# Attention with a routed feed-forward: the sums of the probabilities partly added on GpSimd, Newton chains on GpSimd, all attention steps written out

**Profile.** The page is one execution under the profiler, slowest core; times in us unless marked ns, Lnnn a source line. Parts: engine busy times, 40 slices in busy tenths (PEclk is TensorE's granted clock), DMA queues, the critical chain, the costliest instruction groups (busy, mean ns, idle before and its releaser), DMA issues. The chain is left out here.

```text
span 2052.4 us, 38515 instructions
## 1 busy us (share of the span) xinstructions
PE 1856.9 (90%) x10720; PEld 1046.9 (51%) x10721; DVE 1448.5 (71%) x3607; ACT 1186.4 (58%) x2044; POOL 494.9 (24%) x419
## 2 busy tenths in 40 slices
PE   0599999999999999999999999998389898998987
PEld 0244444444444444444444444443267777776775
DVE  6577777867767877786786877773566666666665
ACT  1066676666756757666676666665255555555554
POOL 1000000000000000000000000000257777777776
PEclk9999999999999999999999999999599999999999
DMA  3887788787877968878787796864268777877784
GB/s 105 119 149 157 131 176 153 138 166 149 160 126 149 185 134 156 171 119 167 148 162 146 127 193 95 172 137 140 75 117 157 137 146 141 156 144 130 143 143 70
DMA packets 173119, 292.06 MB, mean 142 GB/s; under 512 B 37982, under 2 KB 42078, under 8 KB 172944
## 3 DMA queue, kind: packets, MB, share of 16 engines
q1 hardware_dynamic: 140016, 222.26, 54.9%
q0 software_dynamic: 32928, 67.68, 19.0%
HBM read 127.09 MB, written 71.63 MB: 97 GB/s over the span
## 5 line engine op out<-in xcount | busy, mean ns | idle before, releaser
L948 DVE TENSOR_REDUCE mx<-bank 128x1 f32<-128x512 f32 x1024 | 686.9, 685 | 261.8 <-PE bank L735 256.4
L639 ACT ACTIVATE prob<-bank 128x512 f32<-128x512 f32 x1024 | 593.2, 595 | 418.8 <-PE bank L723 418.1
L723 PE MATMUL bank<-stB,stA 100*128 100x512 f32 x1024 | 481.1, 472 | 20.6 <-issue 20.5
L735 PE MATMUL bank<-stA,stB 98*128 98x512 f32 x1024 | 420.8, 413 | 24.6 <-DMA stA<-regrouped_then_w 20.3
L723 PEld LDWEIGHTS bank<-stB,stA 100*128 100x128 f32 x1024 | 195.3, 191 | 308.5 <-ACT prob L639 158.7
L593 POOL TENSOR_TENSOR hold<-ones 128x1 f32<-128x1 f32 x16 | 3.1, 193 | 1210.9 <-PE bank L710 1177.2
L696 PE MATMUL bank<-prob,ones 128*32 128x512 f32 x2048 | 276.4, 612 | 0.0
L696 PE MATMUL bank<-prob,vin 128*32 128x512 f32 x2048 | 272.7, 604 | 0.0
L1146 PE MATMUL bankb<-w_hi,gelu_parts 128*128 x576 | 199.2, 406 | 47.0 <-issue 40.7
L1214 POOL DMA_INDIRECT out_dram<-yout,scatter_ids x144 | 227.5, 1580 | 52.9 <-issue 52.3
L1184 POOL DMA_INDIRECT rows_in<-xn_rows,gather_ids x152 | 180.8, 1190 | 236.2 <-DVE rows_in L1395 195.1
(11 more groups left out here) (184 smaller groups left out, 2133.4 us busy)
## 6 DMA issues: line engine op xcount, KB each, us to landing
stB<-regrouped_then_w SPq DMA_DIRECT2D x192, 256.0 KB, 4.5
stA<-regrouped_then_w SPq DMA_DIRECT2D x192, 256.0 KB, 7.2
x_k_then_w<-in_x_dram SPq DMA_DIRECT2D x16, 1024.0 KB, 8.4
x_k_then_w<-in_ctx_dram SPq DMA_DIRECT2D x16, 1024.0 KB, 12.2
vin<-in_ctx_dram SPq DMA_DIRECT2D x16, 1024.0 KB, 13.5
xres<-in_x_dram SPq DMA_DIRECT2D x16, 1024.0 KB, 8.7
out_dram<-xres SPq DMA_DIRECT2D x16, 1024.0 KB, 10.1
xn_rows<-xn SPq DMA_DIRECT2D x64, 256.0 KB, 6.1
```

What stands on the lines that cost most here:

```text
L639: act.activation(prob[:, u % 2, j, :], psS[j % 2][:, :], ACT.Exp).then_inc(s_exp, 1)
L723: pe.matmul(psS[j % 2][:, :], stA[0:100, g, j, kt * P:(kt + 1) * P], stB[0:100, g, j, :], start=True, stop=True).then_inc(s_qk, 1)
L735: pe.matmul(psM[s % 2][:, :], stB[0:98, g, j, i * P:(i + 1) * P], stA[0:98, g, j, :], start=True, stop=True).then_inc(s_m, 1)
L948: dve.tensor_reduce(mx[:, s // 4, s % 4:s % 4 + 1], psM[s % 2][:, :], AX.X, ALU.max).then_inc(s_mx, 1)
```

**Old kernel.**

| what | value |
| --- | --- |
| median of 3 runs | 2056.38 us (2055.45 to 2057.36) |
| the profiled execution's own time | 2054.78 us |
| its span in the trace | 2052.4 us |
| TensorE busy | 1856.9 us (90%) |
| VectorE busy | 1448.5 us (71%) |
| ScalarE busy | 1186.4 us (58%) |
| GpSimd busy | 494.9 us (24%) |
| products of probabilities with ones, busy | 276.4 us |
| products of probabilities with values, busy | 272.7 us |
| maxima on VectorE, busy | 686.9 us |

**Task.**

```python
x = x + tanh(g_xattn) * attention(ctx, layernorm(x), b, seq_len)
x = x + tanh(g_ffn) * experts(layernorm(x), w1, b1, w2, b2, centroids, w_route)

# attention: keys and values are the halves of ctx, queries the normalised x
logits  = einsum('bhqd,bhkd->bhqk', Q * dh**-0.5, K) + b + mask(seq_len)
weights = softmax(logits)
out     = einsum('bhqk,bhkd->bhqd', weights, V)

# experts: cosine score plus route score, softmax over the two best of 8
logits = x_norm @ c_norm.T + x @ w_route.T
gates  = top2_softmax(logits)
out    = sum_e gates[e] * (gelu(x @ w1[e] + b1[e]) @ w2[e] + b2[e])
```

**Modification.**

- The buffer of probabilities holds all four key blocks of a group. When the exponentials of a head are there, GpSimd adds the second and the third key block to the first, head by head: eight adds of 128x512 a step. TensorE then multiplies only the added block and the fourth with ones, in the next step, into a bank that is now one of those taken in turns (an eighth kind, SM).
- The chains of small operations that make the inverse square roots of both layer norms (a first guess and three Newton steps) move from VectorE to GpSimd.
- The bank that held the softmax sums now holds the maxima, the routing logits and their sums.
- All steps are written out instead of a loop with a body of eight.
- Buffers of the copied sums, outputs and normalised rows go from two to one, several lie in the space that the second expert weights take later, and some of the small work is moved by a slot or more.

```diff
-TURNS = [("TQ", 3), ("MT", 1), ("TK", 3), ("DT", -1), ("OT", -1), ("XT", -5), ("LG", -5)]
+TURNS = [("TQ", 3), ("SM", -1), ("TK", 3), ("MT", 1), ("DT", -1), ("OT", -1), ("XT", -5), ("LG", -5)]
...
-            prob = sb("prob", [P, 2, HG, S])
-            attT = sb("attT", [P, 2, S])
-            sumT = sb("sumT", [P, 2, S])
+            prob = sb("prob", [P, NT, HG, S])
...
+            psS, psM, psT, psO = banks[0:2], banks[2:4], banks[4:6], banks[6]
+            mx = banks[7][:, 0:NT * HG].rearrange("p (i h) -> p i h", h=HG)
+            logit = banks[7][:, 64:64 + NT * E].rearrange("p (i e) -> p i e", e=E)
+            chosen = banks[7][:, 128:128 + NT * E].rearrange("p (i e) -> p i e", e=E)
+            gsum = banks[7][:, 192:192 + NT]
...
-                for n in range(FIRST, 8):
-                    step(Step(None, n, G))
-                with eng.Fori(1, G // STEPS_IN_BODY - 1) as rnd:
-                    for l in range(STEPS_IN_BODY):
-                        step(Step(rnd, l, G))
-                for n in range(G - STEPS_IN_BODY, G + LAST):
+                for n in range(FIRST, G + LAST):
...
+            def prob_of(st, off, u):
+                return prob[:, u if u >= 2 else (st.l + off + u) % 2, :, :]
...
+                def regroup_k(st):
+                    kpar = ((st.l + 4) // 4) % 2
+                    if st.on(3):
+                        i, before = turn_of(st, "TK")
+                        pool.wait_ge(s_turn[i], before + 1)
+                    pool.wait_ge(s_k[kpar], st.bpair(16, 4, 16))
+                    pool.tensor_copy(kg[:, :, :].rearrange("p i (g c h) -> p (i g) h c", g=NG, h=HG),
+                                     kin[:, kpar, :, :].rearrange("p i (g h c) -> p (i g) h c", g=NG, h=HG)).then_inc(s_kg, 1)
+                def query_scale(st):
+                    b = (st.l + 4) // 4
+                    par = b % 2
+                    c = lambda k: b * LN1 + k
+                    pool.wait_ge(s_stat, 8 * (b + 1))
+                    if b >= 2:
+                        pool.wait_ge(s_xg, b - 1)
+                    pool.tensor_scalar(varx[:, :], mv[:, :, 1], LN_EPS, None, ALU.add).then_inc(s_ln1, 1)
+                    pool.tensor_scalar(shift[:, par, :], mv[:, :, 0], -1.0, None, ALU.mult).then_inc(s_ln1, 1)
+                    rsqrt(pool, rstd[:, par, :], varx2[:, :], varx[:, :], s_ln1, lambda k: c(2 + k))
+                    pool.wait_ge(s_ln1, c(2 + RSQRT_STEPS))
+                    pool.tensor_scalar(rstd[:, par, :], rstd[:, par, :], live[:, b:b + 1], float(DH) ** -0.5,
+                                       ALU.mult, ALU.mult).then_inc(s_ln1, 1)
+                    pool.wait_ge(s_ln1, c(3 + RSQRT_STEPS))
+                    pool.tensor_tensor(shift[:, par, :], shift[:, par, :], rstd[:, par, :], ALU.mult).then_inc(s_ln1, 1)
+                def row_scale(st):
+                    b = (st.l - 5) // 4
+                    c = lambda k: b * LN2 + k
+                    pool.wait_ge(s_rows, NT * (b + 1))
+                    if b >= 1:
+                        pool.wait_ge(s_xn2, NT * b)
+                        pool.wait_ge(s_inv, b)
+                    pool.tensor_scalar(varb[:, 0:NT], mvb[:, :, 1], LN_EPS, None, ALU.add).then_inc(s_ln2, 1)
+                    pool.tensor_copy(varb[:, NT:2 * NT], mvb[:, :, 1]).then_inc(s_ln2, 1)
+                    pool.tensor_scalar(shift2[:, :], mvb[:, :, 0], -1.0, None, ALU.mult).then_inc(s_ln2, 1)
+                    rsqrt(pool, rsb[:, :], rst[:, :], varb[:, :], s_ln2, lambda k: c(3 + k))
+                    pool.wait_ge(s_ln2, c(ROW_READY - 1))
+                    pool.tensor_tensor(shift2[:, :], shift2[:, :], rsb[:, 0:NT], ALU.mult).then_inc(s_ln2, 1)
+                    pool.tensor_tensor(nrm[:, 0, :], varb[:, NT:2 * NT], rsb[:, NT:2 * NT], ALU.mult).then_inc(s_ln2, 1)
+                    pool.wait_ge(s_ln2, c(LN2 - 2))
+                    pool.tensor_tensor(nrm[:, 1, :], nrm[:, 0, :], rsb[:, 0:NT], ALU.mult).then_inc(s_ln2, 1)
+                    pool.wait_ge(s_ln2, c(LN2 - 1))
+                    pool.tensor_scalar(nrm[:, 1, :], nrm[:, 1, :], float(D) ** 0.5, NORM_EPS, ALU.mult, ALU.max).then_inc(s_ln2, 1)
                 def step(st):
                     if st.g() == 0 and st.on(4):
-                        kpar = ((st.l + 4) // 4) % 2
-                        if st.on(3):
-                            i, before = turn_of(st, "TK")
-                            pool.wait_ge(s_turn[i], before + 1)
-                        pool.wait_ge(s_k[kpar], st.bpair(16, 4, 16))
-                        pool.tensor_tensor(hold[:, 6 + kpar:7 + kpar], ones[:, 0:1], ones[:, 0:1], ALU.add)
-                        pool.tensor_copy(kg[:, :, :].rearrange("p i (g c h) -> p (i g) h c", g=NG, h=HG),
-                                         kin[:, kpar, :, :].rearrange("p i (g h c) -> p (i g) h c", g=NG, h=HG)).then_inc(s_kg, 1)
+                        query_scale(st)
+                        regroup_k(st)
+                    if st.g() == 1 and st.on(-5):
+                        row_scale(st)
+                    if st.on(0):
+                        first, more, then = [prob_of(st, 0, u) for u in range(3)]
+                        pool.wait_ge(s_pv, st.count(PV, 0, 1))
+                        for j in range(HG):
+                            pool.wait_ge(s_exp, st.count(16, 0, HG + j + 1))
+                            pool.tensor_tensor(first[:, j, :], first[:, j, :], more[:, j, :], ALU.add).then_inc(s_acc, 1)
+                        for j in range(HG):
+                            pool.wait_ge(s_exp, st.count(16, 0, 2 * HG + j + 1))
+                            pool.wait_ge(s_acc, st.count(ADDS, 0, j + 1))
+                            pool.tensor_tensor(first[:, j, :], first[:, j, :], then[:, j, :], ALU.add).then_inc(s_acc, 1)
                 all_steps(pool, step)
...
-                            if j == 0 and (u >= 2 or st.rnd is not None or st.l >= 1):
-                                act.wait_ge(s_pv, st.count(8, 0, 2 * u - 2))
+                            if j == 0 and st.l >= 1:
+                                act.wait_ge(s_pv, st.count(PV, -1, (2, 1, 3, NT)[u]))
+                                if u in (0, 2):
+                                    act.wait_ge(s_acc, st.count(ADDS, -1, ADDS if u else HG))
+                                else:
+                                    i, before = turn_of(st, "SM")
+                                    act.wait_ge(s_turn[i], before + 1)
                             act.wait_ge(s_qk, st.count(16, 0, s + 1))
-                            act.activation(prob[:, u % 2, j, :], psS[j % 2][:, :], ACT.Exp).then_inc(s_exp, 1)
+                            act.activation(prob_of(st, 0, u)[:, j, :], psS[j % 2][:, :], ACT.Exp).then_inc(s_exp, 1)
...
+                        if s == 2 and st.on(-1):
+                            act.wait_ge(s_pv, st.count(PV, -1, NT))
+                            if st.l >= 2:
+                                b, before = turn_of(st, "OT", -1)
                                 act.wait_ge(s_turn[b], before + 1)
-                            act.activation(dst[:, (st.l + 1) % 2, :], src[:, :], ACT.Copy).then_inc(s_out, 1)
+                            act.activation(attT[:, :], psO[:, :], ACT.Copy).then_inc(s_out, 1)
+                        if s == 3 and st.on(-1):
+                            if st.l >= 2:
+                                b, before = turn_of(st, "DT", -1)
+                                act.wait_ge(s_turn[b], before + 1)
+                            bank, took = take_turn(act, st, "SM")
+                            act.activation(sumT[:, :], bank[:, :], ACT.Copy).then_inc(took, 1)
...
+                def values(st, off, u):
+                    kt, g, p = NT - 1 - u, st.g(off), prob_of(st, off, u)
                     vpar = ((st.l + off) // 4) % 2
-                    if not values:
-                        pe.wait_ge(s_exp, st.count(16, off, 4 * u + 4))
+                    pe.wait_ge(s_exp, st.count(16, off, HG * u + HG))
                     if u == 0:
-                        if values:
-                            pe.wait_ge(s_v[vpar], st.bpair(16, off, 16))
-                        if st.rnd is not None or st.l + off >= 1:
-                            pe.wait_ge(s_out, st.count(2, off, 0 if values else -1))
-                    bank = psO if values else psD
+                        pe.wait_ge(s_v[vpar], st.bpair(16, off, 16))
+                        if st.l + off >= 1:
+                            pe.wait_ge(s_out, st.count(1, off, 0))
                     for j in range(HG):
                         c0 = (HG * g + j) * DH
-                        lhs = vin[:, vpar, kt, c0:c0 + DH] if values else ones[:, 0:DH]
-                        last = pe.matmul(bank[DH * j:DH * (j + 1), :], lhs, prob[:, u % 2, j, :],
+                        last = pe.matmul(psO[DH * j:DH * (j + 1), :], vin[:, vpar, kt, c0:c0 + DH], p[:, j, :],
```

(134 more changed lines are left out.)

190 lines of the change are left out of this document (59 added, 131 removed).

**Effect.** Faster: a run takes 5.5% less time than it did.

The changed kernel takes 1942.11 us (1940.64 to 1944.13, 4 runs) against 2055.99 us before: a ratio of 0.9446 with a 95% interval of 0.9429 to 0.9462, or 114 us less. The time lies within the predicted range, 8 us under the predicted 1950.

What follows compares the result with a forecast made beforehand. TensorE was taken to set the attention's pace, busy 195.9 of 200 us. From 2056 us, 128 came off for halved ones-products and 24 went back for bursts: about 1952; predicted 1950 us, range 1915 to 2000.

Steps and rivals of the forecast that it cites:

- 104 us net: Whole kernel: 128 us saved on ones-products less 24 us given back in bursts, 2056 - 128 + 24 = about 1952 us.
- What the blocks of ones cost TensorE: Attention, TensorE: four blocks a step become two at 1.00 us each, saving 2.0 us a step, 128 us over 64 steps.
- What is given back in bursts: Attention: TensorE waits when VectorE has two long operations in a row; 0.3 to 0.5 us a step, 20 to 30 us.
- Writing the steps out should bring little: Attention loop: writing out its steps was expected to bring little; no size was given.
- GpSimd's price: Attention, GpSimd: eight 512-wide adds at 1.3 us, 10.4 us; with other work some 14 us of a 19 us step.
- the slower outcome with adds of 2.0 us: GpSimd needs 20 us a step, holding up exponentials and sums at 21.5: about 2080 us; slower given 0.05.
- The Newton chains as off the path: VectorE in attention: loses some 40 operations of about 0.16 us per four steps, 1.6 us a step, off the path.

**Why the prediction was right, and where its steps were not.**

The time was right: 1950 us forecast, 1942.11 measured. The main cause of the gain is the one it named. TensorE sets the pace of the attention, and it multiplies two blocks of probabilities with ones in a step where it multiplied four. With four blocks put back into the changed kernel (each of its two multiplied twice) it took 2051.51 us, 109 us more. The second cause is the loop: the kernel before, with its attention steps only written out, took 2026.27 us, 30 us less than before.

That the number came within 8 us is in part luck. The sum had 104 us net for all but the loop, and nothing for the loop. From the written-out kernel to the changed one it is 84 us, and the 30 of the loop more than made up for the 20 that were missing.

In what follows a step is the work for four heads of one batch, 64 in all, and a slot is one of its 16 parts, each with one product of logits on TensorE. What went right and wrong, point by point:

- **What the blocks of ones cost TensorE** was put at 2.0 us a step, two blocks of 1.00. It is more. By the starts of its products, a step takes 20.42 us in the kernel before when written out; the changed kernel has 18.94, of which about 1.0 is waiting. The work in a step therefore shrank by some 2.5 us. Most of that is the blocks: four that stood singly between other products added 1.0 to 1.1 us to their slots each, and the run of sixteen instructions that replaced them adds 1.97. The rest lies in the new order of the other products and is not shown singly.
- **What is given back in bursts**, TensorE's waits for a bank of maxima when VectorE has two long operations in a row, was put at 0.3 to 0.5 us a step. All waits together are about 1.0, two to three times as much. Of that the idle column of TensorE shows only 0.4; the rest shows in slots with the same work before and after. The mechanism is there: with the scaling of the outputs and the addition to the residual on VectorE cut to an eighth the step fell by 0.38 us, to 18.56, and the attention by 22 us. What the prediction left out is ScalarE, behind whose longer operations the exponentials stand. With its normalising of the rows and the copy of their transpose cut likewise the step fell by 0.13. By the trace its normalising of the queries holds exponentials up too, in one step of four (TensorE then waits 0.9 us, and 0.6 with those two cut), and so does its copy of the turned maxima in each step (0.2 us), but no run took these away. The net, 1.5 us a step or 95 us in 64 steps, came near the forecast 104 since both terms were too small.
- **"Writing the steps out should bring little"** is the step that failed; it had no term. Between two rounds of the loop TensorE was idle for 4.1 us, five times, and in the 8 us from its next product on the granted clock was 0.61 to 0.79, a mean of time at 1.2 GHz and at 2.4. Of the 30 us that this cost, 20.5 are idle time. The page Runtime: NRT & Kernel Launch of the Trainium skill says, in Instruction fetch mechanics, that a taken branch to a place outside the fetched pages stalls until the page is there, and names this as a reason to unroll. The trace agrees with a stop of 4.1 us at each turn of the loop, and says "issue" for its cause; that it is the fetch, no run here shows. The rows that the prediction read held such a stop: in the 195.9 of 200 us that TensorE was busy, the missing 4.1 us are one, the granted clock of 0.99 has the same source, and the step of 21.1 us is a mean of seven steps of 20.4 and one of about 27.
- **GpSimd's price** was right: 1.3 us an add was assumed from a copy of 2048 in 4.05 us, and 1.29 measured, so the slower outcome with adds of 2.0 us did not come about. A small operation takes 0.20. GpSimd is busy 13 us of an 18.9 us step, where 14 was forecast. With the adds cut to 8 of 512 columns, and GpSimd at a third of its work, the attention ended within 0.6 us of the same time. The Trainium skill's GPSIMD Engine Reference, in Key points, warns of contention with VectorE on the shared SBUF interfaces, for VectorE instructions in a 2-port mode or with two SBUF inputs. The long operations of VectorE in this attention read at most one full-width tensor from SBUF, so no run here shows the case of two; its statistics over 512 columns from SBUF took 683 ns, and 684 before.
- **The Newton chains as off the path**, the small operations for the inverse square roots, were not tried alone, and neither were the single buffers. The kernel before, when written out, has hardly a wait in its slots, so there was nothing on VectorE's side to win there; in the changed kernel, where VectorE is busy 80% of the time, their absence may help.
- **The ends** had no term. From the last product of logits to the first gather it takes 5.5 us longer than before. The experts took 4.6 us longer in the profiled execution; with the loop alone written out it was 5.7, and why is not shown.

The sum as the traces have it: the last product of logits starts 32 us earlier with the loop written out and another 91 us earlier in the changed kernel, and what follows takes 10 us longer: 113 us, the difference between the two profiled spans.

**What to carry to other kernels.**

Where the busiest engine's "busy" is modelled, compare the starts of equal pieces of work before and after: of the 1.0 us of waiting in each step only 0.4 showed as idle time. A hardware loop around a full pipeline has a price at each turn (here 6 us, with the clock that falls after the stop), so look for stops put down to "issue" at equal distances before calling a loop free. An operation that looks movable may also be the one that returns a shared bank, as the addition to the residual on VectorE was: moving it two slots of the step later, with its neighbours, took one wait of 0.23 us away and made another of 0.84.

**What was not expected of the hardware.**

- A stop of TensorE of 4.1 us between rounds of a loop, and a granted clock of 0.84 and then 0.74 in the two stretches of 8 us around it; products that take 0.50 us elsewhere took 0.79 there.
- Blocks of eight products with ones cost 1.00 us when they stand alone between other work, but sixteen in a row take 1.9, and two more blocks behind them only 1.71 together.
- GpSimd streamed 10 us of two-input adds in each step of 18.9 us, beside a DMA share of 0.90, and no other engine took longer for it.
